# A graph network on one core: five units gathered ahead of the first round, and softmax laps of six units

**Trace summary.** The page is one execution under the profiler, slowest core; times in us unless marked ns, Lnnn a source line. Parts: engine busy times, 40 slices in busy tenths (PEclk is TensorE's granted clock), DMA queues, the critical chain, the costliest instruction groups (busy, mean ns, idle before and its releaser), DMA issues. The chain is left out here.

```text
span 7386.4 us, 157168 instructions
## 1 busy us (share of the span) xinstructions
PE 6334.9 (86%) x49135; PEld 3554.4 (48%) x49135; DVE 6398.1 (87%) x9424; ACT 2938.5 (40%) x4203; POOL 5423.0 (73%) x5636
## 2 busy tenths in 40 slices
PE   2999999999799999999789999999967777777776
PEld 2555555555455555555445555555534444444444
DVE  5899999999599999999779999999977888888886
ACT  2333333334234333343334333433324554545453
POOL 3777777777677777777677777777767777777774
PEclk9999999999799999999889999999968888888886
DMA  9344444444244444444334444444423444444442
GB/s 360 93 116 117 117 113 117 119 113 114 57 115 120 113 116 119 115 112 119 93 77 117 116 119 115 113 118 116 116 67 114 133 133 133 134 132 134 129 134 85
DMA packets 1183261, 885.54 MB, mean 120 GB/s; under 512 B 803667, under 2 KB 956310, under 8 KB 1182806
## 3 DMA queue, kind: packets, MB, share of 16 engines
q1 hardware_dynamic: 747782, 381.93, 18.8%
q0 software_dynamic: 180848, 191.17, 12.3%
q10 hardware_dynamic: 254304, 308.44, 11.9%
HBM read 506.58 MB, written 374.35 MB: 119 GB/s over the span
## 5 line engine op out<-in xcount | busy, mean ns | idle before, releaser
L700 POOL DMA_INDIRECT G<-table,idx x5232 | 4997.5, 955 | 1617.8 <-issue 1611.1
L1026 PE MATMUL psN<-oh,pieces 128*64 128x512 bf16 x36456 | 4227.1, 389 | 31.2 <-DVE big L1525 15.8
L1337 DVE TENSOR_SCALAR oh<-away 128x1026 bf16<-128x1026 int16 (+1 forms) x5765 | 3234.5, 623 | 124.8 <-PE psN L1026 35.4
L1026 PEld LDWEIGHTS psN<-oh,pieces 128*64 128x64 bf16 x36456 | 2068.9, 112 | 1953.7 <-issue 209.3
L819 ACT ACTIVATE psN<-pre 128x512 f32<-128x512 f32 x588 | 353.8, 602 | 2757.4 <-DVE pre L1378 2665.8
L1384 DVE TENSOR_TENSOR_SCAN sT<-keep,sT,psN 128x512 f32<-128x512 uint8 x588 | 747.4, 1271 | 51.2 <-ACT psN L819 47.4
L1369 DVE TENSOR_TENSOR_SCAN afill<-keep,afill,psV 128x512 f32<-128x512 uint8 x588 | 747.8, 1272 | 21.4 <-PE psV L1049 16.8
L807 ACT ACTIVATE oh<-apart 128x1026 bf16<-128x1026 bf16 x613 | 650.8, 1062 | 279.0 <-PE psB L1026 156.2
L803 ACT ACTIVATE apart<-away,lane_minus 128x1026 bf16<-128x1026 int16 x613 | 696.2, 1136 | 73.2 <-DVE away L1329 69.0
L1057 PE MATMUL psB<-At,wc 32*128 32x512 f32 x984 | 366.7, 684 | 327.7 <-DMA At<-attr 246.2
L1035 PE MATMUL psS<-ident,sT 128*128 128x128 f32 x2364 | 414.5, 301 | 133.8 <-DVE sT L1384 133.8
(11 more groups left out here) (155 smaller groups left out, 4240.3 us busy)
## 6 DMA issues: line engine op xcount, KB each, us to landing
V<-start_rows SPq DMA_DIRECT2D x1176, 128.0 KB
sums<-So ACTq DMA_DIRECT2D x1176, 128.0 KB
numden<-So ACTq DMA_DIRECT2D x392, 256.0 KB
G<-table,idx POOLq DMA_INDIRECT x5232
near<-layer_rows SPq DMA_DIRECT2D x103, 513.0 KB
start_rows<-So SPq DMA_DIRECT2D x32, 1617.0 KB, 13.8
maxima<-big ACTq DMA_DIRECT2D x196, 256.0 KB
keep<-keep_d SPq DMA_DIRECT2D x198, 192.0 KB
```

Of the source, the lines that this page charges most:

```text
L700: pool.indirect_dma_start(out=G[:, g, k, h, :], out_offset=None, in_=table, in_offset=bass.IndirectOffsetOnAxis(ap=idx[:, q, c + 2 * k + h ...
L1026: ins = pe.matmul(bank[D * h:D * h + D, :], pieces[:, a, s, :], oh[:, n, h, 0:UE], start=(bank is psD and a == 0 and s == 0), stop=False, ...
L1337: ts(hot_rows(oh_at(q, a), late), away_rows(q, late), float(a), None, ALU.is_equal).then_inc(oh_ready, 1)
```

**Starting point.**

| | us |
|---|---|
| time, median of 3 runs (7386.21 to 7396.03) | 7386.36 |
| the profiled execution: own time / span | 7388.43 / 7386.4 |
| busy over the span: TensorE / VectorE / ScalarE / POOL | 6334.9 / 6398.1 / 2938.5 / 5423.0 |
| busy from 700 to 1900 us (first round): TensorE / VectorE / POOL | 1091.02 / 1079.40 / 893.46 |
| busy from 6000 to 7100 us (softmax): TensorE / VectorE / ScalarE / POOL | 863.61 / 956.40 / 556.03 / 839.73 |
| granted TensorE clock in these two stretches | 0.96 / 0.87 |
| TensorE idle ahead of the attribute product, in all three rounds, until an attribute load had landed | 246.2 |
| gathers of the first round: first / last start | 244.1 / 1860.9 |
| last gather of the softmax stage starts | 7257.4 |

**Task.**

```python
for l in range(3):
    m_in = jnp.concatenate([x[dst], x[src], edge_attr], axis=1)
    m = jax.nn.relu(m_in @ msg_w[l] + msg_b[l])
    agg = jax.ops.segment_sum(m, dst, num_segments=n)
    x = jax.nn.relu(jnp.concatenate([x, agg], axis=1) @ upd_w[l] + upd_b[l])
...
msg = jax.nn.relu(x[src]) + EPS
logits = msg * t
e = jnp.exp(logits - segment_max(logits, dst)[dst])
agg = segment_sum(msg * e / segment_sum(e, dst)[dst], dst)
out = relu((agg + x) @ W1 + b1) @ W2 + b2
```

**Patch.** The softmax laps have six units, 32 of them, and four gathered units follow as a tail (before: 28 laps of seven). The 49 picks of a lap are dealt to its units as 11, 11, 10, 10, 7, 0 (before 10, 10, 10, 10, 9, 0, 0). Around the picked unit VectorE, ScalarE and TensorE run the steps in another order. In the first round the table is stored by SP between clears 15 to 27, and POOL gathers the first five units ahead of its wait for the clears and its scatters, in two portions around the reduction for the seam. The loads of indices, attributes, edge weights and masks for the first round are issued earlier, and in the later rounds the table is stored as its groups come. The ring for the destination gathers has 20 slots instead of 24.

```diff
-LAP = 7
+LAP = 6
-TURNS = -(-E // (2 * UE * TURN))
+TURNS = 16
+LATE_TAIL = 4
+EARLY_UNITS = 2
+FIRST_STORE = 15
-ROW_SLOTS = 24
+ROW_SLOTS = 20
-LATE = (10, 10, 10, 10, 9, 0, 0)
+LATE = (11, 11, 10, 10, 7, 0)
...
 def back_to(j):
-    if dense(j):
-        return LAP
-    return 3 if j % LAP >= 3 else 4
+    return LAP if dense(j) or j % LAP == 2 else 3
...
# SP
             for q in range(EARLY_CLEARS, CLEARS):
                 clear(q)
+                if FIRST_STORE <= q < FIRST_STORE + NG:
+                    sp.wait_ge(ab_ready, q - FIRST_STORE + 1)
+                    store_table(q - FIRST_STORE)
...
# POOL
+            pool.wait_ge(row_counted, NT)
+            pool.wait_ge(table_stored, 16 * NG)
+            for j in range(EARLY_UNITS):
+                layer_fetch(0, 0, j)
+            pool.wait_ge(seam_parts, 1)
+            pool.partition_all_reduce(seam_all[:, :], seam_part[:, :], P, bass.bass_isa.ReduceOp.add).then_inc(seam_reduced, 1)
+            for j in range(EARLY_UNITS, LAYER_LAP - 1):
+                layer_fetch(0, 0, j)
+            pool.wait_ge(index_ready, 2)
+            all_cleared(pool)
+            scatter(0)
+            for j in range(LAYER_LAP, LAYER_TURN - 1):
+                layer_fetch(0, 0, j)
+            fetch_turns(0, 1)
+            take_sums(0)
...
             with pool.Fori(0, TURNS) as i:
                 for j in range(TURN):
                     if not dense(j):
...
+                        late_fetch(i, j)
+            for j in range(LATE_TAIL):
+                late_fetch(TURNS, j)
...
# TensorE, softmax (ScalarE in the same way)
             def turn(i, first=False):
                 for j in range(TURN):
+                    if dense(j + 1):
+                        picks(i, j)
+                        back(*ahead(i, j))
+                        front(*after(*after(i, j)))
+                        continue
+                    if not dense(j + 2):
                         front(*after(*after(i, j)))
                     picks(i, j)
                     if not (first and j == 0):
                         back(*ahead(i, j))
...
# VectorE, softmax
             def turn(i, last=False):
                 for j in range(TURN):
-                    if not (last and j == TURN - 1):
+                    ends = last and j // LAP == LAPS - 1
+                    if dense(j + 1):
+                        if not ends:
+                            spread(i * LAPS + (LAYERS * HOT_LAPS + j // LAP + 1), 1 - j // LAP, late=True)
+                            late_hot(*after(*after(i, j)), slice(0, 3))
+                        back(i, j)
+                        front(*after(i, j))
+                    elif dense(j):
+                        if not ends:
+                            late_hot(*after(i, j), slice(3, 5))
+                        front(*after(i, j))
+                        if not ends:
+                            late_hot(*after(i, j), slice(5, 8))
+                        back(i, j)
+                        if not ends:
+                            late_hot(*after(i, j), slice(8, None))
+                    else:
                         front(*after(i, j))
                         late_hot(*after(i, j))
-                    back(i, j)
-                    if j % LAP == 4 and not (last and j // LAP == LAPS - 1):
-                        spread(i * LAPS + (LAYERS * HOT_LAPS + j // LAP + 1), 1 - j // LAP, late=True)
+                        back(i, j)
```

More of the change, by code:

```diff
@@ L44 @@
 HOT_LAPS = HEAD + LAYER_LAPS
-UNITS = TURN * TURNS
+UNITS = TURN * TURNS + LATE_TAIL
 assert HEAD + LAYER_TURN * LAYER_TURNS + TAIL == UNITS
@@ L73 @@
 assert NEAR % 3 == 0 and NEAR // 2 % 2 == 1
-LATE = (10, 10, 10, 10, 9, 0, 0)
+LATE = (11, 11, 10, 10, 7, 0)
 LAYER_PICKS = (8, 8, 8, 8, 8, 9)
-assert UNITS * 2 * UE >= E and LATE[-1] == 0 and sum(LATE) == LAP * LAP == NT
+assert UNITS * 2 * UE >= E and LATE[-1] == 0 and sum(LATE) == NT
 assert sum(LAYER_PICKS) == NT and (LAPS * NT) % OH_SLOTS == 0 and CREDIT > OH_SLOTS and CREDIT > TURN
@@ L296, in message_bank @@
         def message_bank(j):
-            return psD if dense(j) else psM[slot(j) % 3]
+            return psD if dense(j) else psM[j % LAP % 3]
         def update_columns(g):
@@ L433, in build @@
         src_l = src.rearrange("(l p k) -> l p k", p=P, k=FETCHED * 2 * K)
-        keep_next = keep_d[:, 1:1 + HALF].rearrange("h (l e) -> h l e", e=PAD)
+        keep_next = keep_d[:, 1:1 + (ALL_LAPS + 1) * PAD].rearrange("h (l e) -> h l e", e=PAD)
         rows_l = src_rows.rearrange("(l e) -> l e", e=NEAR)
@@ L473, in _, with load_edge_weights, load_attr, store_table @@
             sp.dma_start(t_col[:, :], t.partition_broadcast(P)).then_inc(mlp_loaded, 16)
+            def load_edge_weights(l):
+                for c in (0, 2 * ED):
+                    sp.dma_start(wc[c:c + ED, 0:D], msg_w[l, 2 * D:2 * D + ED, :]).then_inc(edge_weights_in, 16)
+                    sp.dma_start(wc[c + ED:c + 2 * ED, D:2 * D], msg_w[l, 2 * D:2 * D + ED, :]).then_inc(edge_weights_in, 16)
+            def load_attr(u, w, j, e):
+                x = j % LAYER_LAP
+                sp.wait_ge(b_ready, freed(w, 4 + x % 2))
+                sp.dma_start(At[attr_rows(x), e, :], attr_u[u]).then_inc(attr_ready[e], 16)
+            def store_table(g):
+                c0, n = GROUPS[g]
+                sp.dma_start(table_v[:, c0:c0 + n, :], ab[:, c0:c0 + n, D:2 * D]).then_inc(table_stored, 16)
+            def load_layer_idx(n, q):
+                sp.dma_start(idx[:, q, 0:(LAYER_LAP - 1) * 2 * K], layer_src_l[n]).then_inc(idx_ready[q], 16)
+            def load_layer_keep(n, q):
+                for h in range(2):
+                    sp.dma_start(keep[D * h:D * h + D, q, 0:LAYER_LAP * UE],
+                                 layer_keep_l[h, n].partition_broadcast(D)).then_inc(keep_loaded[q], 16)
+            def load_head_keep():
+                for h in range(2):
+                    sp.dma_start(keep[D * h:D * h + D, 1, 0:HEAD * UE],
+                                 keep_d[h, 0:HEAD * UE].partition_broadcast(D)).then_inc(keep_loaded[1], 16)
+            def load_layer_near(n):
+                sp.dma_start(near[:, :], layer_rows_l[n].partition_broadcast(P)).then_inc(near_loaded, 16)
             sp.wait_ge(v_step, WEIGHTS_CLEAR)
             table_weights(0)
+            load_edge_weights(0)
+            load_layer_idx(0, 0)
+            load_layer_idx(1, 1)
+            for j in range(HEAD):
+                load_attr(j, j, j, 0)
             zeros = So[:, :, :].rearrange("p r f -> p (r f)")[:, 0:ZW].unsqueeze(1)
@@ L495, in _ @@
             sp.wait_ge(keep_padded, 32)
+            load_layer_near(0)
+            load_head_keep()
+            load_layer_keep(0, 0)
             sp.wait_ge(v_step, 1)
@@ L532, in round_edges @@
                 sp.wait_ge(tab_mult, l * NG + NG)
-                for c in (0, 2 * ED):
-                    sp.dma_start(wc[c:c + ED, 0:D], msg_w[l, 2 * D:2 * D + ED, :]).then_inc(edge_weights_in, 16)
-                    sp.dma_start(wc[c + ED:c + 2 * ED, D:2 * D], msg_w[l, 2 * D:2 * D + ED, :]).then_inc(edge_weights_in, 16)
                 sp.dma_start(wu[:, :], upd_w[l, :, :]).then_inc(upd_weights_in, 16)
                 sp.dma_start(ub_col[:, :], upd_b[bass.ds(l, 1), :].rearrange("a f -> f a")).then_inc(upd_weights_in, 16)
-                for g, (c0, n) in enumerate(GROUPS):
-                    sp.wait_ge(ab_ready, l * NG + g + 1)
-                    sp.dma_start(table_v[:, c0:c0 + n, :], ab[:, c0:c0 + n, D:2 * D]).then_inc(table_stored, 16)
                 if not isinstance(l, int):
+                    sp.wait_ge(ab_ready, l * NG + NG)
+                    sp.sem_inc(sp_turn, 1)
                     table_weights(l + 1)
[L544 to L548, removed]
                 def load_starts(u, w, j):
@@ L554, in load_starts @@
                         sp.dma_start(V[:, j % 2, :, h, :], start_u[h, u]).then_inc(v_ready[j % 2], 16)
-                for j in range(HEAD):
-                    load_attr(j, l * UNITS + j, j, 0)
                 for n in range(1, HEAD + 1):
@@ L560, in round_edges @@
                     load_layer_near(n)
+                all_cleared(sp)
                 sp.wait_ge(seam_got, l * 16 + 16)
@@ L598, in round_edges @@
                     sp.wait_ge(s_stored[r], l * (16 * UNITS) + (16 * UNITS + 32))
-                sp.dma_start(seam_sum[:, :], sums[HALF - 1, :].partition_broadcast(P)).then_inc(seam_loaded, 16)
[L601 to L606, removed]
+                if not isinstance(l, int):
+                    sp.sem_inc(sp_turn, 1)
+                    load_edge_weights(l + 1)
+                    for j in range(HEAD):
+                        load_attr(j, l * UNITS + (UNITS + j), j, 0)
+                sp.dma_start(seam_sum[:, :], sums[HALF - 1, :].partition_broadcast(P)).then_inc(seam_loaded, 16)
+                if not isinstance(l, int):
+                    for g in range(NG):
```

(108 more changed lines are left out.)

**Forecast.** The prediction took POOL, the gather engine, to bound the stages the change touches. From 7386 us it took 42 us for the softmax and 20 us for the first round, giving 7324 us, range 7285 to 7375.

**After the run.** Run time stayed within half a per cent, down by 0.12%.

| | before | after |
|---|---|---|
| time, median of 20 runs, us | 7386.82 | 7376.8 |
| ratio after / before, 95% interval | | 0.9988 [0.9983, 0.9994] |
| span of the profiled execution, us | 7386.4 | 7371.0 |
| busy VectorE / TensorE over the span, us | 6398.1 / 6334.9 | 6476.6 / 6385.1 |
| first round: last gather starts, us | 1860.9 | 1858.5 |

The kernel became 10 us faster by the medians (15.4 us by the two profiled spans), where 62 us were forecast. Up to the softmax nothing is left of a gain (the first gather of that stage starts at 5520.8 us, before at 5520.7 us). In the softmax the last gather comes 37.1 us earlier, but POOL then waits 70.0 us for the last sums, before 47.2 us.

A forecast was written before the change was run, and what follows sets the result against it.

The forecast's parts named there:

- 42 us: Softmax stage: net gain forecast from fewer gathers (-32 us), VectorE stalls (15 us charged) and a shorter end (-25 us).
- 20 us: First round: gain taken from moving 40 gathers into POOL's idle time, out of a net -18 to -24 us.
- That POOL bounds the softmax, so that 32 fewer gathers are worth 32 us: Softmax: 1312 gathers instead of 1344 save 41 us at 1.29 us; 9 us charged for 196 more one-hots: -32 us.
- if POOL stays the bound, with a lap of about 51.7 us: Softmax: condition on the -32 us, that POOL still sets the lap of six units.
- The forecast of VectorE's work in a lap: Softmax: VectorE's load of 48.8 us per lap of six, 94% of the lap.
- The stalls: Softmax: some VectorE stalls expected at 94% load, charged at 15 us.
- the wait for the last sums falls from 47.2 us to about 22 us: End of softmax: four units without picks let the other engines catch up with POOL, worth -25 us.
- the gathers ahead of the first round are worth 18 to 24 us: First round: 40 gathers moved into POOL's idle time take 50 us from the round; scatters start 32 us later.
- POOL's price for a gather in the softmax: Softmax, late stretch: each gather takes 0.984 us plus about 0.305 us of issue, 1.29 us.
- the other engines can follow POOL in the first round: First round: TensorE idles 82 us a round for attribute loads held behind gathers, so others can follow; -20 us taken.
- The forecast's strongest case on the other side: Softmax: picked unit's chain or VectorE's stalls stretch the lap to 55.5 us, costing 61 us more; kernel near 7427 us.

**Why the prediction was wrong.**

**The main cause.** The change made VectorE the engine that sets the softmax's lap. It takes 53.06 us for a lap of six, POOL 51.6 us. The 32 gathers saved are real, but VectorE had to make 196 more one-hots for them, and it fell behind the gathers from 19.4 us in the second lap to 59.1 us in the 31st. With an eighth of POOL's gathers left out the lap stayed at 52.9 us, and POOL came to collect the sums at 7291.03 us instead of 7291.23 us. With the one-hots over half their columns the lap fell to 51.3 us and the profiled span by 46 us, though there the gathers became faster as well. So the softmax gave 14 us instead of 42 us in the profiled executions, and gathering ahead in the first round gave nothing instead of 20 us.

**That POOL bounds the softmax, so that 32 fewer gathers are worth 32 us.** The first half was right of the kernel before, and the last gather came 37.1 us earlier. The step that failed is the next one, "if POOL stays the bound, with a lap of about 51.7 us". The forecast of VectorE's work in a lap was right (48.8 us; measured 1015.5 of 1100 us in laps of 53.06 us, 49.0 us). The stalls were mis-sized: 15 us over the stage were charged, half a microsecond a lap above POOL's; measured are 4.1 us of VectorE's idle time a lap, which puts its lap 1.5 us above POOL's, some 47 us over 32 laps. A gap in each pass of VectorE's loop, which is two laps, with no engine to wait for, stood in the trace of the kernel before as well (29.4 us in nine gaps, 6000 to 7100 us; after the change 24.3 us in ten) and has no term of its own in the forecast. It is 1.2 of the 4.1 us.

**That at the end the wait for the last sums falls from 47.2 us to about 22 us.** This step failed by the most: the wait rose to 70.0 us. When POOL had made its last gather, VectorE was in the middle of the last lap, at its third unit, with the four units of the tail still to come: what it had lost lap by lap. So the 37.1 us of the last gather came down to 14.35 us at the end of the stage (7305.58 to 7291.23 us). The forecast had counted -25 us here; it was 22.8 us the other way.

**That the gathers ahead of the first round are worth 18 to 24 us.** They were worth nothing: with that part of the change alone the kernel measured a ratio of 0.9999 [0.9990, 1.0008]. The idea was sound, POOL's work after its start does set the round; the time of the start was wrong. The forecast had the table's last store issued at about 137 us, between the clears, and landing near 150 us. SP issued it at 149.17 us, with twelve other table stores among the clears before it, and the gathers began at 161.26 us; the 12 us from issue to landing are about what was forecast. A wait of 6.08 us ahead of the reduction that stands between the gathers was not counted either. With the table stored four clears earlier in this part alone the gathers began at 144.75 us and the kernel fell by 17 us (7368.98 beside 7385.51 us).

**What was right.** POOL's price for a gather in the softmax (1.29 us), VectorE's work in a lap, and that the other engines can follow POOL in the first round, which the 17 us show. The forecast's strongest case on the other side, a lap of 55.5 us by stalls, named the right engine among its causes; the lap went a third of the way there.

**What to carry to other kernels.**

When a change takes work from the engine that sets a stage and gives some to one that is 87% busy, compare the two laps with the idle time of the second engine in them, not its work alone; a stall that stands in the trace of before and depends on no other engine will still be there. An engine that falls behind by 1.5 us a lap shows nowhere in the first engine's pace while the buffers between them have room, and pays at the end of the stage, all at once. Work moved into an idle stretch is worth only what of it fits between its last input and the end of that stretch: work out when that input is issued in the new order of its queue, as well as how long it takes to land.

**What the runs showed of the hardware.**

POOL's indirect DMAs lengthen while VectorE runs certain work on SBUF. After the change one gather ahead of the first round took 5.01 us and one 3.92 us, beside two 128x3136 operations of VectorE with two inputs in SBUF; their usual length is 0.94 us. The timeline of both engines:

```profile
195.07 3.42 DVE L1405 TENSOR_TENSOR nodes<-big,pieces 128x3136 f32<-128x3136 f32 x1
195.40 5.01 POOL L718 DMA_INDIRECT G<-table,idx  x1 [0.30 <-issue]
...
200.39 3.42 DVE L1409 TENSOR_TENSOR pieces<-nodes,pieces 128x3136 bf16<-128x3136 f32 x1
200.71 3.92 POOL L718 DMA_INDIRECT G<-table,idx  x1 [0.30 <-issue]
```

Before the change the scatters met the same two operations (4.31 and 3.93 us there), so this moved: the scatters, from their first start to the row for the seam, now take 64.2 us instead of 72.7 us. In the softmax many gathers beside the 1024-wide one-hots take 1.09 us, and the mean fell from 987 to 962 ns when those one-hots were half as wide. The Trainium skill, SBUF — State Buffer, section "SBUF: two separate sides", says that one pair of ports is shared by VectorE, for certain kinds of its operations, and GpSimd, and that whichever instruction starts first holds it alone until its end. The two long gathers agree: each starts inside a VectorE operation and ends after it. The one of 5.01 us ends at 200.41 us, after the cast that follows that operation (198.53 to 200.35 us) as well. The 0.15 us beside a one-hot is less than the one-hot itself (0.37 us), and why is not shown. Not every compare does it: in the first round the one-hots are 1026 wide and take 0.62 us each, and a gather keeps its 0.944 us there.

After the change VectorE's gap of about 2.4 us in the softmax comes ten times in 1100 us, once in two laps, which is once in each pass of its loop. The Trainium skill, Runtime: NRT & Kernel Launch, section "Instruction fetch mechanics", says that a taken branch to a place outside the instructions held makes the engine fetch them first. No run here took the loop away, so that this is the cause is not shown.

TensorE's granted clock in the softmax rose from 0.87 to 0.94 of full speed while it was busy for 918.9 instead of 863.6 us of 1100 us. Both are means of a stretch in which the clock changes between its two levels, 2.4 and 1.2 GHz. The rise can have won little: VectorE's wait for the picks was 14.7 us before and 5.5 us after. What raised it is not shown.
